# GpSimd scales the down weights in place and makes their low halves, with the orders of four engines rewritten

**Profiler page.** One profiled execution on the slowest core, in us unless ns is written; L12 is line 12 of the kernel. 1 busy time (PEld: TensorE's weight loads), 2 busy tenths in 40 slices (PEclk: granted clock), 3 DMA queues, 4 the chain that ended last, 5 costly groups with the idle time before them and its releaser, 6 DMA issues.

```text
span 239.5 us, 6556 instructions
## 1 busy us (share of the span) xinstructions
PE 225.0 (94%) x2324; PEld 194.8 (81%) x2324; DVE 188.9 (79%) x492; ACT 174.4 (73%) x471; POOL 102.2 (43%) x200
## 2 busy tenths in 40 slices
PE   6699978999889999999999999999999999999993
PEld 4588766878678889888998889898888888888882
DVE  2857989999998798779977998779877976883452
ACT  3967988799595879688868876887878783862340
POOL 0234771406643276418560756065624660342130
PEclk9689999999999999999999999999999999999999
DMA  6894452000001000100000000100010001001001
GB/s 194 276 410 146 145 174 93 3 0 4 1 3 44 3 0 3 47 3 0 3 32 15 1 4 4 44 0 3 4 45 0 3 3 44 3 0 44 4 1 47
DMA packets 6417, 11.08 MB, mean 46 GB/s; under 512 B 1136, under 2 KB 2032, under 8 KB 6256
## 3 DMA queue, kind: packets, MB, share of 16 engines
q1 hardware_dynamic: 5952, 10.32, 12.3%
q10 hardware_dynamic: 432, 0.34, 0.4%
HBM read 8.55 MB, written 2.10 MB: 44 GB/s over the span
## 4 chain that ended last, share of the span: by engine, by line
PE 69%; DVE 3%; issue 1%; ACT 1%; DVEq 0%; ACTq 0%
PE mlp_ps L732 17%; PE mlp_ps L734 16%; PE mlp_ps L733 16%; PE half_ps L833 4%; PE half_ps L824 3%; PE half_ps L842 3%; PE bank_b L732 2%; PE bank_a L854 1%; PE bank_a L733 1%; PE bank_a L734 1%; PE bank_a L732 1%; PE mlp_ps L878 1%; PE bank_b L733 1%; PE bank_b L734 1%; PE bank_b L807 1%
## 5 line engine op out<-in xcount | busy, mean ns | idle before, releaser
L732 PE MATMUL mlp_ps<-h_hi,wgu_hi 128*128 128x256 f16 x256 | 70.0, 274 | 0.4 <-DVE wgu_lo L1250 0.3
L734 PE MATMUL mlp_ps<-h_hi,wgu_lo 128*128 128x256 f16 x256 | 69.8, 273 | 0.0
L733 PE MATMUL mlp_ps<-h_lo,wgu_hi 128*128 128x256 f16 x256 | 69.8, 273 | 0.0
L356 POOL TENSOR_TENSOR m_lo<-wgu_sb,m_hi 128x512 f16<-128x512 f32 x31 | 36.0, 1161 | 36.2 <-ACT m_hi L536 36.2
L486 ACT ACTIVATE probs<-half_ps,minus_max,unscale 128x128 f32<-128x128 f32 x120 | 45.2, 465 | 5.0 <-DVE minus_max L1186 4.9
L732 PE MATMUL mlp_ps<-wd_hi,m_hi 128*128 128x256 f16 x128 | 35.1, 274 | 0.8 <-DVE wd_lo L1250 0.8
L733 PE MATMUL mlp_ps<-wd_lo,m_hi 128*128 128x256 f16 x128 | 34.9, 273 | 0.0
L734 PE MATMUL mlp_ps<-wd_hi,m_lo 128*128 128x256 f16 x128 | 34.9, 273 | 0.0
L732 PEld LDWEIGHTS mlp_ps<-h_hi,wgu_hi 128*128 128x128 f16 x256 | 25.0, 97 | 5.9 <-DVE wgu_lo L1250 0.9
L531 ACT ACTIVATE wgu_sb<-mlp_ps,gate_scale 128x512 f32<-128x512 f32 x32 | 21.9, 686 | 10.6 <-PE mlp_ps L734 10.0
L1296 DVE SCALAR_TENSOR_TENSOR wgu_sb<-wgu_sb,mlp_ps 128x512 f32<-128x512 f32 x32 | 21.7, 679 | 7.6 <-ACT wgu_sb L531 7.5
(11 more groups left out here) (169 smaller groups left out, 550.0 us busy)
## 6 DMA issues: line engine op xcount, KB each, us to landing
wgu_sb<-in_wgu_dram SPq DMA_DIRECT2D x2, 1024.0 KB, 8.9
xT_sb<-in_xT_dram SPq DMA_DIRECT2D x7, 256.0 KB, 2.9
x_sb<-in_x_dram SPq DMA_DIRECT2D x7, 256.0 KB, 3.3
out_dram<-x_sb SPq DMA_DIRECT2D x7, 256.0 KB, 2.0
wd_sb<-in_wd_dram SPq DMA_DIRECT2D x1, 1024.0 KB, 11.8
tw_sb<-in_tw_dram SPq DMA_DIRECT2D x2, 256.0 KB, 3.7
wqkv_sb<-in_wqkv_dram ACTq DMA_DIRECT2D x1, 320.0 KB, 3.9
x_sb<-in_x_dram SPq DMA_DIRECT2D x2, 128.0 KB, 3.0
```

What stands on the lines that cost most here:

```text
L356: nc.gpsimd.tensor_tensor(m_lo[:, 2 * q:2 * q + 2], act_m[q % 2], m_hi[:, 2 * q:2 * q + 2], ALU.subtract).then_inc(m_lo_done, 1)
L732: nc.tensor.matmul(out_ap, a_hi, b_hi, start=first, stop=False)
L733: nc.tensor.matmul(out_ap, a_hi, b_lo, start=False, stop=False)
L734: return nc.tensor.matmul(out_ap, a_lo, b_hi, start=False, stop=last)
```

**Starting point.**

| | before |
|---|---|
| median of 3 runs | 239.51 us |
| profiled execution, its own time | 241.29 us |
| its span in the trace | 239.5 us |
| TensorE busy | 225.0 us (94%) |
| VectorE busy | 188.9 us (79%) |
| ScalarE busy | 174.4 us (73%) |
| GpSimd busy | 102.2 us (43%) |
| TensorE / VectorE / GpSimd busy, 20 to 30 us | 9.35 / 9.07 / 5.24 |
| the same, 30 to 40 us | 8.10 / 9.07 / 5.33 |
| the same, 40 to 50 us | 9.19 / 9.78 / 2.66 |
| the same, 50 to 60 us | 9.40 / 9.85 / 3.94 |
| TensorE on zeros (L739), 20 us and later | 56 matmuls, 7.25 us, last start 43.1 us |

**Computes.**

```python
# x (16, 128, 256) f32, cond (16, 256); HIDDEN 256, 8 query heads and 1 key/value head of 32, INTER 1024
h = x * rsqrt(mean(x*x) + eps) * (ln1_w * (1 + cond @ ln1_tw.T))
q, k, v = h @ Wq.T, h @ Wk.T, h @ Wv.T          # rope on q and k
ctx = softmax(q @ k.T / sqrt(32)) @ v
x = x + ctx @ Wo.T
h = x * rsqrt(mean(x*x) + eps) * (ln2_w * (1 + cond @ ln2_tw.T))
return x + (silu(h @ Wg.T) * (h @ Wu.T)) @ Wd.T
```

**Patch.** The four down weight parts are multiplied by their scale in place by GpSimd. ScalarE then makes the high halves from the scaled tile with a plain copy, and GpSimd subtracts them for the low halves; VectorE's four operations for these low halves are gone. TensorE waits for the low halves on a semaphore of their own. The orders of GpSimd, ScalarE, TensorE and VectorE are all different, in the start, in the loop over groups and at the end.

```diff
@@ gpsimd
+            def down_weight_scaled(i):
+                wide, hi, lo = mlp_w[i]
+                pool.wait_ge(ld_wd, 16)
+                pool.wait_ge(gram_mm, 2)
+                pool.wait_ge(mlp_scale_done, 2)
+                nc.gpsimd.tensor_tensor(wide, wide, mlp_scale[:, 2:3].unsqueeze(2).broadcast_to([P, 2, HID]), ALU.mult).then_inc(wd_scaled, 1)
+
+            def down_weight_low(i):
+                wide, hi, lo = mlp_w[i]
+                pool.wait_ge(wd_scaled, i + 1 - len(halves))
+                pool.wait_ge(w_hi_act, i + 1 - W_VECTOR)
+                nc.gpsimd.tensor_tensor(lo, wide, hi, ALU.subtract).then_inc(wd_lo_done, 1)
...
+            down_weight_scaled(8)
             split_v(2)
...
+            down_weight_scaled(9)
             qk_low(3)
+            down_weight_low(8)
+            rstd1_of(4, 0)
+            down_weight_low(9)
             split_v(3)
+            down_weight_scaled(10)
+            rstd2_of(2, 0)
+            low_of_pair(0, 0)
             rope_sum(4)
-            rstd2_of(2, 0)
+            down_weight_low(10)
             qk_low(4)
-            low_of_pair(0, 0)
             low_of_pair(0, 1)
+            down_weight_scaled(11)
             split_v(4)
...
             low_of_pair(0, 3)
+            down_weight_low(11)
@@ scalar
-                act.wait_ge(*((ld_wgu[i // 4], 16) if n == 0 else (ld_wd, 16)))
-                act.wait_ge(mlp_scale_done, n + 1)
-                nc.scalar.activation(hi, wide, ACT.Copy, scale=mlp_scale[:, n + 1:n + 2]).then_inc(w_hi_act, 1)
+                if n == 0:
+                    act.wait_ge(ld_wgu[i // 4], 16)
+                    act.wait_ge(mlp_scale_done, 1)
+                    nc.scalar.activation(hi, wide, ACT.Copy, scale=mlp_scale[:, 1:2]).then_inc(w_hi_act, 1)
+                else:
+                    act.wait_ge(wd_scaled, i + 1 - len(halves))
+                    nc.scalar.activation(hi, wide, ACT.Copy).then_inc(w_hi_act, 1)
...
             k_out(1)
             q_out(1)
-            p_high(0, 0)
-            exps(0, 1)
+            weight_high(4)
+            weight_high(5)
+            p_high(0, 1)
+            weight_high(6)
@@ tensor
-                        pe.wait_ge(w_lo, 9 + k)
+                        pe.wait_ge(wd_lo_done, 1 + k)
...
             turn_probs(2, 1)
-            mlp_piece(0, 0, True)
+            keep_warm(4)
             context(2, 0)
-            mlp_piece(0, 1, True)
-            mlp_piece(0, 2, True)
+            turn_x2(1, 1, None)
+            keep_warm(1)
             context(2, 1)
             turn_qk(3)
+            mlp_piece(0, 0, True)
+            turn_context(2, True)
+            mlp_piece(0, 1, True)
+            scores(3)
...
             for g in range(2, G - 1):
...
                 context(2 * g, 1)
                 mlp_piece(g - 1, 0, True)
+                turn_qk(2 * g + 1)
                 mlp_piece(g - 1, 1, True)
-                turn_qk(2 * g + 1)
+                turn_context(2 * g, True)
                 mlp_piece(g - 1, 2, True)
+                scores(2 * g + 1)
                 mlp_piece(g - 1, 3, True)
-                turn_context(2 * g, True)
-                scores(2 * g + 1)
@@ vector
                 wide, hi, lo = mlp_w[i]
-                n = 0 if i < len(halves) else 1
...
-                dve.wait_ge(mlp_scale_done, n + 1)
-                nc.vector.scalar_tensor_tensor(lo, wide, mlp_scale[:, n + 1:n + 2], hi, ALU.mult, ALU.subtract).then_inc(w_lo, 1)
+                dve.wait_ge(mlp_scale_done, 1)
+                nc.vector.scalar_tensor_tensor(lo, wide, mlp_scale[:, 1:2], hi, ALU.mult, ALU.subtract).then_inc(w_lo, 1)
...
-            weight_low(8)
...
-            weight_low(9)
...
-            weight_low(10)
...
-            weight_low(11)
```

More of the change, by code:

```diff
@@ L367, in _ @@
             rstd1_of(0, 0)
+            v_unscales()
             rstd1_of(1, 1)
             qk_low(0)
+            o_weight_low()
             rstd1_of(2, 0)
+            rstd1_of(3, 1)
             split_v(0)
             qk_low(1)
-            v_unscales()
+            mlp_scales(0)
             mlp_invs(0)
-            mlp_scales(0)
-            split_v(1)
-            o_weight_low()
             rope_sum(2)
             mlp_scales(1)
+            split_v(1)
             mlp_invs(1)
+            down_weight_scaled(8)
             split_v(2)
-            rstd1_of(3, 1)
             qk_low(2)
-            rstd1_of(4, 0)
             rstd2_of(0, 0)
@@ L402, in _ @@
                 qk_low(2 * g + 1)
+                split_v(2 * g + 1)
                 rstd1_of(2 * g + 2, 0)
-                split_v(2 * g + 1)
+                rope_sum(2 * g + 2)
                 rstd2_of(2 * g, 0)
-                rope_sum(2 * g + 2)
                 qk_low(2 * g + 2)
@@ L409, in _ @@
                 low_of_pair(g - 1, 0)
+                low_of_pair(g - 1, 1)
                 split_v(2 * g + 2)
[L411 removed]
                 low_of_pair(g - 1, 2)
@@ L417, in _ @@
             split_v(15)
+            rstd2_of(14, 0)
             low_of_pair(6, 0)
-            rstd2_of(14, 0)
             low_of_pair(6, 1)
@@ L576, in _ @@
             qkv_weight_high()
+            square1(0, 0, None)
             qkv_weight_norms()
-            square1(0, 0, None)
             square1(1, 1, None)
+            o_weight_high()
             norm1_high(0, 0, None)
+            norm1_high(1, 1, None)
             rope_tables()
-            norm1_high(1, 1, None)
             load_exp()
             qkv_out(0, 0)
-            o_weight_high()
             norm1_high(2, 0, 1)
             square1(2, 0, 1)
+            norm1_high(3, 1, 1)
             qk_high(0)
@@ L591, in _ @@
             q_out(0)
+            square1(3, 1, 1)
             qk_high(1)
             exps(0, 0)
+            exps(0, 1)
+            p_high(0, 0)
             k_out(1)
             q_out(1)
-            p_high(0, 0)
-            exps(0, 1)
+            weight_high(4)
+            weight_high(5)
+            p_high(0, 1)
+            weight_high(6)
             qkv_out(2, 0)
             exps(1, 0)
-            p_high(0, 1)
             exps(1, 1)
@@ L603, in _ @@
             p_high(1, 1)
-            square1(3, 1, 1)
             c_high(0)
-            weight_high(4)
-            square1(4, 0, 2)
             qk_high(2)
-            norm1_high(3, 1, 1)
-            weight_high(5)
             c_high(1)
             square2(0, 0)
-            square1(5, 1, 2)
-            norm1_high(4, 0, 2)
[L615 to L620, removed]
+            weight_high(7)
+            weight_high(8)
+            k_out(2)
+            q_out(2)
+            square2(1, 1)
+            norm1_high(4, 0, 2)
             exps(2, 0)
@@ L624, in _ @@
             p_high(2, 0)
-            weight_high(7)
+            norm2_high(0)
             p_high(2, 1)
             qk_high(3)
+            norm2_high(1)
+            square1(4, 0, 2)
             k_out(3)
             q_out(3)
+            weight_high(9)
+            norm1_high(5, 1, 2)
+            c_high(2)
             tanh_of_pair(0, 0)
-            c_high(2)
-            weight_high(8)
-            weight_high(9)
-            weight_high(10)
[L635 to L644, removed]
+            square1(5, 1, 2)
+            exps(3, 0)
+            exps(3, 1)
+            tanh_of_pair(0, 1)
+            square2(2, 0)
+            qkv_out(4, 0)
+            p_high(3, 0)
+            high_of_pair(0, 0)
+            p_high(3, 1)
+            high_of_pair(0, 1)
+            weight_high(10)
             norm2_high(2)
             tanh_of_pair(0, 2)
+            qk_high(4)
             k_out(4)
-            high_of_pair(0, 1)
             q_out(4)
@@ L651, in _ @@
             tanh_of_pair(0, 3)
+            weight_high(11)
             high_of_pair(0, 2)
-            weight_high(11)
+            square2(3, 1)
             exps(4, 0)
-            square2(3, 1)
+            high_of_pair(0, 3)
             exps(4, 1)
             qkv_out(5, 1)
-            high_of_pair(0, 3)
             for g in range(2, G - 1):
                 p_high(2 * g, 0)
-                norm1_high(2 * g + 2, 0, g + 1)
                 p_high(2 * g, 1)
-                square1(2 * g + 2, 0, g + 1)
                 norm2_high(2 * g - 1)
                 qk_high(2 * g + 1)
+                norm1_high(2 * g + 2, 0, g + 1)
+                square1(2 * g + 2, 0, g + 1)
                 k_out(2 * g + 1)
                 q_out(2 * g + 1)
-                norm1_high(2 * g + 3, 1, g + 1)
                 c_high(2 * g)
-                square1(2 * g + 3, 1, g + 1)
                 tanh_of_pair(g - 1, 0)
                 exps(2 * g + 1, 0)
+                qkv_out(2 * g + 2, 0)
+                square2(2 * g, 0)
+                norm1_high(2 * g + 3, 1, g + 1)
                 exps(2 * g + 1, 1)
-                square2(2 * g, 0)
-                qkv_out(2 * g + 2, 0)
                 tanh_of_pair(g - 1, 1)
                 p_high(2 * g + 1, 0)
```

(222 more changed lines are left out.)

5 lines of the change are left out of this document (2 added, 3 removed).

**After the run.** Run time went up by 3.3%.

The changed kernel takes 248.09 us (median of 4 runs, 247.51 to 249.6) against 240.44 us for the kernel before in the same series. The ratio is 1.0333, with a 95% interval of 1.0279 to 1.0387. It is slower. (Runs of one kernel differ by up to 4.5 us; a run more than 1.5% above the fastest of its kernel counts in the median that is given, but not in the ratio.)

A forecast was written before the change was run, and what follows sets the result against it. It took VectorE to bound 60 to 70 us and TensorE to be full from about 70 us; -1.4 + 0.9 - 1.0 = -1.5 us, halved to -0.8 us, gave 238.7 us, range 236.3 to 241.3.

The forecast's parts named there:

- From about 70 us on TensorE is full, so the end moves only by what is idle before that.: From about 70 us: TensorE full, 10.00 of 10 us in 90 to 100 us, so only earlier idle or zero work counts.
- VectorE is relieved by 3.0 us in the start.: VectorE, which bounds 60 to 70 us, loses four operations of 0.74 us, 3.0 us in all.
- the -1.4 us of the sum: TensorE, 60 to 70 us: the 0.8 us low-half wait goes, and half of the 1.1 us context wait.
- GpSimd's eight operations block VectorE and take 3.6 us back.: Eight GpSimd operations of about 1.17 us; every second blocks VectorE by 0.9 us, so 3.6 us return and the relief is spent.
- The pair of 1.50 us: VectorE's pair making an input's low half: 0.61 us alone, 1.50 us beside GpSimd's 128x512 subtraction, ending as that ends.
- Small waits of TensorE up to 60 us, "some 3 us by the table", may shrink by 1 us.: TensorE up to 60 us: smaller waits, some 3 us in all, may shrink, counted as -1.0 us.
- The first MLP piece starts about 1 us later, 0.9 us of it lost.: In the start, the piece moves behind sequence 2's second context and its low half; four more pairs on zeros cost 0.9 us.
- The matmuls on zeros: TensorE before the first MLP piece: four more pairs on zeros at 0.11 us a matmul, 0.9 us.
- The strongest way to the other side: TensorE turns the context too early in the loop, 242 us.: Loop: context turned after two MLP pieces, not four; 0.4 us wait in five groups, with blocking in the start, gives 242 us.

**Why the prediction was wrong.**

The prediction was 238.7 us, in a range of 236.3 to 241.3. The measured time is 248.09 us, 3.3% slower than before. The main cause is the new order of the engines in the loop over groups, not the moved weight work. With the loop and the tail of before put into the changed kernel it took 241.88 us, 0.5% above the kernel before. In the loop, VectorE's scaling of a row maximum (128x4 numbers, 0.23 us) had been moved ahead of the residual addition, and there it meets GpSimd's 128x512 subtraction. It takes 0.90 to 1.23 us in each of five groups. The residual, its norm and its transpose on TensorE then come late, and the group takes 26.31 us in place of 25.01. With this one subtraction cut to an eighth and no order touched, the scaling took 0.36 us, the group 25.53 us and the kernel 244.92 us. So this collision is 0.78 of the 1.30 us a group; the rest is described below and not shown.

- **"From about 70 us on TensorE is full, so the end moves only by what is idle before that."** This step failed, and it carries the miss. That an engine was full in the old order says nothing of a new order: the queue around every wait in the loop was rewritten. TensorE fell from 10.00 to 9.28 us busy between 90 and 100 us. Over the five groups the loop lost 5.6 of the 7.7 us by which the last output came later. The prediction allowed the loop no term in its sum, only "small waits" taken off the gain.
- **VectorE is relieved by 3.0 us in the start.** Right: its four low halves are gone, and its busy time from 20 us to the output of the first group fell from 49.31 to 46.26 us. The wait for a low half of the down weights (0.8 us) went, as forecast, and the 1.1 us for the context became 0.4 us. So the -1.4 us of the sum was there, but other losses outweighed it.
- **GpSimd's eight operations block VectorE and take 3.6 us back.** The mechanism was right, its place and its size were wrong. The VectorE operations beside the eight new ones were stretched by 0.05 us in all; most of them read PSUM. Once the loss fell on GpSimd: its subtraction took 1.67 in place of 1.16 us beside a low half (128x512, both inputs in SBUF) that VectorE had begun 0.09 us earlier. Of all VectorE operations between 20 and 74 us those stretched by more than 0.15 us lost 0.9 us, against 1.9 us before. (The pair of 1.50 us on which the term rests ends 0.14 us after GpSimd's subtraction, not with it; the size of 0.9 us is right.) The blocking that cost was by an old GpSimd operation in the loop, where the new order put a VectorE operation beside it that is open to it. That this scaling is open to it stood in the trace of before, at 64.30 us (1.20 in place of 0.23 us), and the prediction did not use it.
- **Small waits of TensorE up to 60 us, "some 3 us by the table", may shrink by 1 us.** Misread and of the wrong sign: the table's four stretches leave 4.0 us idle, and in the changed kernel it was 5.4 us.
- **The first MLP piece starts about 1 us later, 0.9 us of it lost.** Mis-sized: it starts 2.5 us later (46.67 against 44.13 us), and the first output comes 1.5 us later, so the start as a whole loses and does not gain. The matmuls on zeros were sized rightly, 64 in place of 56. With the down weights alone moved to GpSimd and all other orders as before, the kernel took 242.35 us, 0.7% more, and its wait for a low half of the down weights was 1.5 us in place of 0.8; so the shift of the work is no gain in either of the two orders of the start.
- **The strongest way to the other side: TensorE turns the context too early in the loop, 242 us.** Not it: in the loop no wait for the normalised context is listed. It had the right place, the loop, and the right kind of cause, a consumer that comes too early; the one that waits is the transpose of the normalised residual. That transpose, moved ahead alone in the kernel before, cost 0.6 us a group and 243.17 us in all. Moved back in the changed kernel it gave nothing (248.61 us), for the late chain then met the transpose of the probabilities with the same 0.7 us.

What is left open: without the collision the group still takes 25.53 us, 0.5 us more than before. The spacing of TensorE's instructions, set beside that of the kernel before, puts 0.25 us of it between the output projection and the next sequence's input projection, where the weight load waits 0.29 us for an input's low half that VectorE now makes behind a row maximum. About another 0.25 us lies in small gaps behind gate and up pieces, the largest of them 0.16 us. None of this was tried alone, and neither was TensorE's new place for the output projection, 0.9 us later in the group than before: with VectorE's order put back, the residual addition waited 0.36 us for it, and the group still took 25.74 us. One more VectorE operation is stretched in each of the five groups, a pair that makes the input's low half (1.14 in place of 0.61 us) beside GpSimd's 128x288 addition for the rotary embedding. VectorE is idle for 0.60 us right behind it, so it seems to cost little; that is not shown.

The 1.5 us of the start were not split by a run. The trace offers one part: the scaling of a residual (`x2n`) began at 56.64 us beside a 128x512 subtraction of GpSimd that both kernels have and took 1.28 in place of 0.34 us, and TensorE's transpose waited 0.84 us for it.

**What to carry to other kernels.**

When an order is rewritten, go through each cross-engine chain of the steady loop and compare when its result is there with when its consumer stands; a saturated engine is full only in the order that was traced. A loss per turn of a loop can outweigh a gain in its start: here 5.6 us over five turns against 3.0 us of VectorE's work saved. Ahead of a new order, list the operations whose longest is far above their median: here the trace of before had one scaling of 1.20 us among 32 with a median of 0.23 us. If a wait is found at an instruction, move that instruction once: when the wait turns up at the next consumer, look upstream for the operation that is longer than its own median.

**What the runs showed of the hardware.**

A VectorE operation on 128x4 numbers in SBUF took 0.23 us in 31 of its 32 cases in the kernel before, and 1.20 us in the one that began with a 128x512 subtraction of GpSimd (1.16 us). In the changed kernel it took 1.22 or 1.23 us four times beside that subtraction, and 0.90 us where it began 0.28 us behind it; each time it ended with it. Beside a 128x64 subtraction of 0.31 us it took 0.36 us. So for this operation the cost is what is left of GpSimd's instruction, however small VectorE's own work is. A VectorE addition and a reduction with an input from PSUM kept their 0.42 and 0.68 us beside the same 128x512 subtraction.

The Trainium skill, GPSIMD Engine Reference, section "1. Specifications", says that GpSimd shares its SBUF interfaces with VectorE and contends with VectorE's two-port modes and with instructions that have two SBUF inputs. The second half agrees with the rows: a pair of operations with two SBUF inputs took 1.50 us in the kernel before, at 60.08 us beside the same subtraction, and 0.61 us elsewhere, while the addition with one input from SBUF and one from PSUM kept its time. The 128x4 scaling goes from SBUF to SBUF; whether it ran in a two-port mode no row here shows.
